# Text stage of a fused image and text encoder: another order of the work on all engines

**Trace summary.** How to read it: one execution, slowest core, us unless ns; L and a number is a source line. 1 busy time by engine, 2 the same in 40 slices (tenths; PEclk the granted TensorE clock), 3 DMA queues, 4 the chain that set the end, 5 groups by cost and what they waited for, 6 DMA issues and landing times. The chain is left out here.

```text
span 1965.2 us, 35921 instructions
## 1 busy us (share of the span) xinstructions
PE 1440.5 (73%) x10613; PEld 1084.0 (55%) x10613; DVE 1434.3 (73%) x3132; ACT 1247.0 (63%) x3008; POOL 449.0 (23%) x1032
## 2 busy tenths in 40 slices
PE   6888579888888728684444444428999959999967
PEld 6888467777777616462111111115555538888857
DVE  5777555566556648688999999978889857878840
ACT  2555433233333228597999999967999946777741
POOL 6111100000000000022333333334667610101100
PEclk9888789999999868896555555558999979999976
DMA  7666300000000013263111111112333362222200
GB/s 189 183 183 184 132 1 1 10 10 10 10 10 7 4 43 103 90 252 113 33 34 34 34 34 34 34 35 77 104 99 97 103 197 64 77 64 79 69 28 4
DMA packets 88257, 140.99 MB, mean 72 GB/s; under 512 B 12457, under 2 KB 69756, under 8 KB 88066
## 3 DMA queue, kind: packets, MB, share of 16 engines
q1 hardware_dynamic: 86049, 137.99, 24.0%
q0 software_dynamic: 1536, 1.90, 0.4%
q10 hardware_dynamic: 608, 0.31, 0.1%
HBM read 94.36 MB, written 45.80 MB: 71 GB/s over the span
## 5 line engine op out<-in xcount | busy, mean ns | idle before, releaser
L1346 PE MATMUL rw_ps<-rw_qk 32*128 32x273 bf16 x768 | 138.0, 404 | 231.5 <-DVE rw_sums L1381 139.0
L1415 ACT ACTIVATE rw_ps<-rw_ps,rw_nb 128x273 f32<-128x273 f32 x608 | 290.6, 524 | 15.4 <-POOL rw_nb L1313 14.1
L1374 DVE TENSOR_REDUCE rw_nm<-rw_ps 128x2 f32<-128x546 f32 x448 | 292.3, 696 | 10.8 <-PE rw_ps L1346 10.8
L1706 ACT ACTIVATE pr_e<-pr_ps 128x819 f32<-128x819 f32 x288 | 233.8, 854 | 33.5 <-PE pr_ps L1650 26.1
L1346 PEld LDWEIGHTS rw_ps<-rw_qk 32*128 32x128 bf16 x768 | 39.6, 99 | 329.9 <-DVE rw_sums L1381 154.1
L1782 DVE TENSOR_SCALAR pr_p<-pr_e 128x822 bf16<-128x822 f32 x288 | 175.6, 647 | 26.2 <-ACT pr_e L1706 14.2
L1415 ACT ACTIVATION_READ_ACCUMULATOR rw_ps<-rw_ps,rw_nb 128x1 f32 x608 | 164.1, 270 | 0.0
L1650 PE MATMUL pr_ps<-pr_q,raw_tiles 128*128 128x273 bf16 x864 | 151.6, 285 | 12.5 <-DMA pr_q<-kept_QK 12.1
L343 PE MATMUL im_psx<-im_weff,im_xt 120*128 120x193 f32 x784 | 145.1, 351 | 21.3 <-DMA im_xt<-in_xcol 20.6
L343 PEld LDWEIGHTS im_psx<-im_weff,im_xt 120*128 120x128 f32 x784 | 143.0, 207 | 22.1 <-DMA im_xt<-in_xcol 21.1
L1313 POOL TENSOR_TENSOR rw_nb<-rw_nm,c_sc 128x2 f32<-128x2 f32 x448 | 86.0, 194 | 268.4 <-DVE rw_nm L1374 268.4
(11 more groups left out here) (380 smaller groups left out, 3585.9 us busy)
## 6 DMA issues: line engine op xcount, KB each, us to landing
im_xt<-in_xcol SPq DMA_DIRECT2D x49, 480.0 KB, 10.7
kept_QK<-qk_qko SPq DMA_DIRECT2D x32, 411.0 KB, 2.8
rw_qk<-kept_QK SPq DMA_DIRECT2D x32, 411.0 KB
raw_tiles<-kept_QK SPq DMA_DIRECT2D x128, 51.4 KB, 1.8
pr_q<-kept_QK SPq DMA_DIRECT2D x32, 205.5 KB, 2.5
qz_yt<-kept_Y SPq DMA_DIRECT2D x32, 204.8 KB
out_hin<-kept_H SPq DMA_DIRECT2D x26, 252.0 KB, 3.2
out<-out_out SPq DMA_DIRECT2D x26, 252.0 KB, 3.0
```

Source lines behind the costliest of these rows:

```text
L1346: ins = pe.matmul(ps[:, bank + c, 0:N], qk[r, s, 0, g, t * 128:(t + 1) * 128], qk[r, s, 1, g, 0:N], start=True, stop=True)
L1374: v.tensor_reduce(nm[:, s, columns(pair)], ps[:, bank:bank + w, 0:N], AX.X, ALU.max, negate=True).then_inc(maxed, 1)
L1415: ins = act.activation(scores, scores, ACT.Exp, bias=nb[:, s, i:i + 1], scale=alpha, accum_out=zz[s][:, i:i + 1])
L1706: act.activation(e[:, w % 3, :, 0:N], ps[:, 3 * at:3 * at + 3, 0:N], ACT.Exp, scale=alpha).then_inc(exp_done[at], 1)
```

**Timings so far.**

| what | value |
|---|---|
| time, median of 3 | 1958.97 us (1951.82 to 1964.79) |
| profiled execution, its own time | 1966.95 us |
| its span | 1965.2 us |
| text stage | about 260 to 714 us of the span |
| one stretch of it, 450 to 500 us: TensorE busy | 44.5 us, granted clock 0.97 |
| same stretch: VectorE, ScalarE, GpSimd busy | 33.8, 19.1, 4.8 us |
| 464 to 472 us (hidden layer): TensorE busy, granted clock | 7.6 of 8 us, 0.82 |
| TensorE idle in 439.8 to 497 us before the turn of the attention output / before the output projection | 0.7 / 0.8 us |
| output projection, 16 matmul instructions, at 445.8 us and at 669.1 us | 4.5 us, 2.8 us |
| VectorE's addition of epsilon on 77x4 elements, beside GpSimd's 1.80 us addition of the output bias, and by itself | 1.77 us, 0.17 us |

**Reference program.**

```python
def _layer_norm(x, gamma, beta):
    mean = jnp.mean(x, axis=-1, keepdims=True)
    std = jnp.sqrt(jnp.mean((x - mean) ** 2, axis=-1, keepdims=True))
    return (x - mean) / (std + EPS) * gamma + beta
...
x = emb[tokens] + _pos_encoding(L, D, emb.dtype)
q = heads(x @ wq + bq)
k = heads(x @ wk + bk)
v = heads(x @ wv + bv)
scores = jnp.einsum('bhqd,bhkd->bhqk', q, k) / jnp.sqrt(jnp.asarray(dh, x.dtype))
weights = jax.nn.softmax(scores, axis=-1)
attn = jnp.einsum('bhqk,bhkd->bhqd', weights, v)
attn = attn.transpose(0, 2, 1, 3).reshape(B, L, D)
attn_out = attn @ wo + bo
h1 = _layer_norm(x + attn_out, gamma1, beta1)
ff = jax.nn.relu(h1 @ w1 + b1) @ w2 + b2
return _layer_norm(h1 + ff, gamma2, beta2)
```

**Patch.** All four engines go through the text stage in another order.

- TensorE: x and h1 are turned through banks 4 and 5 of the ring, so that 8 slots go by per use of it instead of 6. The turn of the next x follows the turn of the exponentials, its first query tile follows the product with the values, and its first key tile follows the turn of the attention output. The scores of the first half are made before the hidden layer, those of the second half after it. The product of the first half with the values goes to bank 7.
- ScalarE: takes the key tiles before the last two query tiles, moves the values from PSUM to a new buffer `vr`, and writes `yo` (scale and bias) in VectorE's place.
- GpSimd: adds the bias to the values (`vr` to `v`).
- VectorE: one subtraction of the maxima per half instead of four, one addition per two banks instead of two; the second layer norm of group n - 1 is cut into pieces that stand around the softmax of group n; its statistics of the output have their own buffers (`mv3`, `dn3`, `rs3`).

```diff
...
+                def with_bv(n):
+                    pool.wait_ge(vr_ready, n + 1)
+                    pool.tensor_tensor(v[:, :, :], vr[:, :, :], bv.unsqueeze(1).to_broadcast([NTXT, TG, D]), ALU.add
+                                       ).then_inc(v_ready, 1)
+
+                def output_root(g):
+                    pool.wait_ge(var_ready, g * 3 + 3)
+                    pool.tensor_tensor(rs3[:, :], dn3[:, :], C["nhalf"][0:NTXT, 0:TG], ALU.pow).then_inc(std_ready, 1)
+
+                def step(g, more):
+                    deviation(g * 3 + 1)
+                    if more:
+                        with_bo(g + 1)
+                        with_bv(g + 1)
+                    deviation(g * 3 + 2)
+                    output_root(g)
...
+
+                def take_values(n):
+                    act.wait_ge(v_mm, n + 1)
+                    act.activation(vr[:, :, :].rearrange("p (k b) d -> p k (b d)", k=2), ps[0:NTXT, 2:4, 0:2 * D], ACT.Copy
+                                   ).then_inc(vr_ready, 1)
...
+                def take_qkv(n):
+
+                    take_k(n, 3, 0)
+                    take_k(n, 4, 1)
+                    take_k(n, 5, 2)
+                    take_q(n, 6, 1)
+                    take_values(n)
+                    take_q(n, 7, 2)
...
-                    take_turned(2, a_turned, aT_ready, aT, n + 1)
-
-                take_turned(2, x_turned, xT_ready, xT, 1)
-                take_qk(0, 0)
-                attention(0)
-                with act.Fori(0, TGROUPS - 1) as g:
-                    take_turned(2, x_turned, xT_ready, xT, g + 2)
-                    take_qk(g * 12 + 6, 6)
-                    take_hidden(g)
-                    relu(g * 12 + 12, 12)
-                    attention(g + 1)
-                take_hidden(TGROUPS - 1)
-                relu(TGROUPS * 12 - 6, 6)
...
+                    if more:
+                        take_x(n + 1)
+                        take_q(n + 1, 2, 0)
+                    take_attention(n)
...
+                with act.Fori(0, TGROUPS - 3) as it:
+                    take_qkv(it + 2)
+                    hidden(it * 16 + 32)
+                    output(it)
+                    attention(it + 2, True)
...
+                def ring_turns(src, base):
+                    ring_free(base, 1)
+                    for k in range(2):
+                        turn(src, 4 + k, k).then_inc(ring_mm, 1)
+
+                def turn_x(n):
+                    pe.wait_ge(x_ready, n + 1)
+                    ring_turns(xg_all, ring(n))
+
+                def qk_tile(n, slot, kind, k):
+                    ring_tile([wqk[:, h, kind, k * 128:k * 128 + 128] for h in range(2)], xT, ring(n), slot)
+
+                def first_queries(n):
+                    pe.wait_ge(ring_taken, ring(n) + 2)
+                    qk_tile(n, 2, 0, 0)
+
+                def first_keys(n):
+                    if not (isinstance(n, int) and n == 0):
+                        pe.wait_ge(attn_ready, n * 2 - 1)
+                    qk_tile(n, 3, 1, 0)
+
+                def rest_of_qkv(n):
+                    qk_tile(n, 4, 1, 1)
+                    qk_tile(n, 5, 1, 2)
+                    qk_tile(n, 6, 0, 1)
+                    for b in range(TG):
+                        last = project(xT, wv, 2 + b // 2, b)
+                    last.then_inc(v_mm, 1)
+                    qk_tile(n, 7, 0, 2)
+
+                def scores(n, un):
+                    pe.wait_ge(ring_taken, ring(n) + (8 if un == 0 or (isinstance(n, int) and n == 0) else 16))
+                    if un == 0:
+                        pe.wait_ge(vr_ready, n + 1)
+                        if not (isinstance(n, int) and n == 0):
+                            pe.wait_ge(wo_used, n)
+                    for j in range(4):
...
+                def hidden(g, base):
                     pe.wait_ge(h1_ready, g + 1)
-                    turn(h1_all, 0, h1_turned)
-
-                def hidden(g, base, first):
-                    pe.wait_ge(h1T_ready, g + 1)
+                    ring_turns(h1_all, base)
+                    pe.wait_ge(ring_taken, base + 2)
                     for f in range(FT):
-                        ring_tile([w1[:, h, f * 128:(f + 1) * 128] for h in range(2)], h1T, base, f, first)
+                        ring_tile([w1[:, h, f * 128:(f + 1) * 128] for h in range(2)], h1T, base, 2 + f)
...
+                def attention(n, more):
+                    turn_exponentials(n, 0)
+                    turn_exponentials(n, 1)
+                    if more:
+                        pe.wait_ge(pT_ready, n * 2 + 1)
+                        turn_x(n + 1)
+                    values(n, 0)
+                    values(n, 1)
+                    if more:
+                        first_queries(n + 1)
                     pe.wait_ge(attn_ready, n * 2 + 2)
-                    turn(attn_all, 2, a_turned)
+                    turn(attn_all, 2, 0)
+                    turn(attn_all, 3, 1).then_inc(a_turned, 1)
+                    if more:
+                        first_keys(n + 1)
                     pe.wait_ge(aT_ready, n + 1)
                     for b in range(TG):
                         last = project(aT, wo, b // 2, b)
                     last.then_inc(wo_mm, 1)
 
+                def step(n, more):
+                    rest_of_qkv(n)
+                    scores(n, 0)
+                    hidden(n - 1, n * 16)
+                    scores(n, 1)
+                    pe.wait_ge(s_less_max, n * 2 + 1)
+                    second(n * 16 + 8)
+                    attention(n, more)
...
-                with pe.Fori(0, TGROUPS - 1) as g:
-                    turn_x(g + 1)
-                    qkv(g + 1, g * 12 + 6, 6)
-                    turn_hidden(g)
-                    hidden(g, g * 12 + 12, 12)
-                    scores(g + 1, g * 12 + 18)
-                    pe.wait_ge(s_less_max, g * 2 + 3)
-                    second(g * 12 + 18)
...
+                def less_max(n, un):
+                    s = ps[0:NTXT, 4 * un:4 * un + 4, 0:U * NTXT].rearrange("p j (c k) -> p j c k", c=U)
+                    ve.wait_ge(s_mm, n * 2 + (un + 1))
+                    chain(ve.tensor_reduce(mx[:, un, :, :], s, AX.X, ALU.max))
+                    ve.tensor_tensor(e[:, un, :, :, :], s, mx[:, un, :, :].unsqueeze(3).to_broadcast([NTXT, 4, U, NTXT]),
+                                     ALU.subtract).then_inc(s_less_max, 1)
...
+                def shift(g):
+
+                    ve.wait_ge(std_ready, g * 3 + 3)
+                    ve.scalar_tensor_tensor(out=nmr[:, :], in0=mv3[:, :, 0], scalar=-1.0, in1=rs3[:, :],
+                                            op0=ALU.mult, op1=ALU.mult).then_inc(nmr_ready, 1)
+
+                def first_norm(g, after):
+
+                    ve.wait_ge(wo_mm, g + 1)
+                    from_banks(xbo, r1).then_inc(wo_used, 1)
+                    ve.wait_ge(wo_used, g + 1)
+                    stats(r1, mv).then_inc(var_ready, 1)
+                    if after is not None:
+                        shift(after)
+                    normalize(r1, g * 3 + 1, h1n)
+                    chain(ve.tensor_tensor(h1n[:, :, :], h1n[:, :, :], wide(gam1), ALU.mult))
+                    ve.tensor_tensor(h1[:, :, :], h1n[:, :, :], wide(bet1), ALU.add).then_inc(h1_ready, 1)
...
-                def step(g, last):
-                    scores(g + 1)
-                    sums(g + 1)
-                    take_second(g)
-                    attention(g + 1, g * 3 + 2, last)
-                    output(g, g * 3 + 3)
-
...
+                def step(n, more, out):
+                    first_norm(n - 1, n - 2 if out else None)
+                    less_max(n, 0)
+                    if more:
+                        embed(n + 1)
+                    less_max(n, 1)
+                    if out:
+                        largest(n - 2)
+                    sums(n, 0)
+                    take_second(n - 1)
+                    sums(n, 1)
+                    second_norm(n - 1)
+                    second_scaled(n - 1)
+                    scale(n, 0)
+                    chain(ve.tensor_tensor(h1n[:, :, :], h1n[:, :, :], wide(gam2), ALU.mult))
+                    scale(n, 1)
+                    stored(n - 1)
+
...
```

More of the change, by code:

```diff
@@ L519, in _, with ring @@
                 sp.wait_ge(y_stored, 16 * B)
+            LAST = TGROUPS - 1
+            def ring(n):
+                return n * 16 - 8 if not (isinstance(n, int) and n == 0) else 0
             @block.gpsimd
@@ L562, in _ @@
                 act.wait_ge(kT_zeroed, 4)
[L564 to L579, removed]
@@ L581, in take_hidden, with take_ring, take_x @@
-                def take_hidden(g):
-                    take_turned(0, h1_turned, h1T_ready, h1T, g + 1)
-                def relu(base, first):
+                def take_ring(position, slot, k, dst):
+                    act.wait_ge(ring_mm, position + (slot + 1))
+                    R = (128, D2)[k]
```

(199 more changed lines are left out.)

115 lines of the change are left out of this document (46 added, 69 removed).

**Effect.** Run time went down by 3.0%.

The changed kernel takes 1904.58 us (median of 4, 1902.45 to 1907.55) against 1961.88 us before (median of 4, 1951.82 to 1967.92). The ratio is 0.970, 95% interval 0.967 to 0.974: 57 us less, with 51 to 65 us inside the interval.

What follows compares the result with a forecast made beforehand. TensorE was taken to set the text stage's pace. Waits of 4.6 us plus 1 us of clock, 5.6 us for seven periods, give 39 us, less about 1 us of tail: 1959 - 38 = 1921 us, range 1903 to 1940.

Steps and rivals of the forecast that it cites:

- The waits that go: Text stage, within a period: TensorE's waits total 6.6 us in the old order, of which 4.6 us go.
- What was to stay of the waits: TensorE per period: 0.8 us for h1T, 0.6 before the first scores, 0.6 before the second; 2 us stay.
- the layer norm of h1: Text stage: this norm, about 9 us, runs under the keys, values and first half of the scores.
- The clock term: TensorE's matmuls: fewer pauses raise the granted clock (hidden layer 8.1 us, 6.2 at full clock), saving 1 us per period.
- the denser matmuls: Text stage, feared: the clock falls more often under them; part of a case 3 us per period slower, 1980 us.
- The rival of the prediction: GpSimd's 1.8 us addition holds VectorE, h1 late, clock lower, ring waits: 3 us more per period, 1980 us; slower over 1%: 0.03.
- The longer tail: End of the text stage, where ScalarE now normalises the output: about 1 us taken off the saving.

**Why the prediction was right in its direction and short in its size.**

**The main cause.** The text stage ran at TensorE's pace, but for the stretch from each output projection to the values, which VectorE held up; the new order took away most of TensorE's standing still, and with that the low clock that the standing still had brought. Over seven periods the stage fell from 393.9 to 333.3 us: 37.9 us fewer without a matmul, and 22.7 us less busy time for the same matmuls as the granted clock went from 0.95 to 1.00. Of the parts that were undone one at a time the split of the scores counts most: with both halves of the scores put back behind the hidden layer the kernel took 1948.5 us instead of 1904.6, since TensorE then waited 3.8 us for h1 and 1.0 us for the maxima in every period, and was busy 2.7 us longer. With the next group's turned x, first query tile and first key tile put back behind the output projection it took 1935.1 us. The two parts cost 44 and 30 us when undone singly, more together than the 57 us of the whole change, as each makes the other worth more: once x and two tiles have moved ahead of the output projection, too little work stands before the turn of h1, and the first half of the scores fills that gap. The wait of 3.8 us for h1 did not exist in the periods of the kernel before. Against the kernel before, timed beside each, all but the split gained 16 us, and all but the early tiles 32 us. What VectorE's merged subtractions, the pieces of its second layer norm and ScalarE's early key tiles are worth was not measured by itself.

**The prediction forecast 38 us less and a time of 1921 us; 57 us less and 1904.6 us came, at the fast edge of the range of 1903 to 1940.** Two of its terms were too small, by 0.8 and 2.2 us a period.

**The waits that go, put at 4.6 us a period, were 5.4 us in the mean of seven periods, and 5.8 us in the five middle ones.** The prediction read TensorE's waits from one period, in which the wait for VectorE's values was 1.1 us. Over five periods it is 2.1 us in the mean and 2.8 us at most. In the period that was read TensorE had come late, as its clock had been 0.82 and the hidden layer took 8.1 us; where the layer ran at full clock, in 6.5 us, it waited 2.8 us. What held it was VectorE: from the output projection to the values VectorE worked through one row of both layer norms and the output, 21.2 us in each of four periods that were looked at, whatever TensorE's clock. The prediction named no such limit and took VectorE, at 60% busy, for an engine with room. Moving the values alone off that row, in the old order, removed this wait, but the whole time fell by only 3 us (1964.7 to 1961.3): the other waits stayed, and in the profiled execution, where the seven periods were 13.5 us shorter, 6 us were lost again at the two ends of the stage, most of them to a lower clock.

**What was to stay of the waits, 2.0 us, was right in its sum.** 0.6 us for the turned h1, 0.8 us before the first half of the scores and 0.6 us before the second were measured, where 0.8, 0.6 and 0.6 us had been forecast. The forecast that the layer norm of h1 would run under the keys, the values and the first half of the scores held too: the norm took 10.4 us where about 9 had been put, h1 was ready at 478.23 us, and its turn began at 478.70 us.

**The clock term, put at 1 us a period, was the step that failed by most.** Busy time per period fell by 3.6 us in the five middle periods (49.2 to 45.6) and by 3.2 us in the mean of seven. The prediction took the low clock of the hidden layer as its measure (and 6.2 us for it at full clock, where the traces have 6.48). That layer lay inside VectorE's row, where slow matmuls were hidden by the wait behind it; the costly dips lay behind the row, where scores or output projection ran slow and the way from the values to the next projection took 36.7 us instead of 33.4. And it assumed that only a part of the dips would go; from the second period on all of them went. The 3.2 us are TensorE's busy time, and not all of that was time of the kernel: a period before with the clock full behind the row took 54.6 us (21.2 and 33.4), and seven of these are 382 us, so by this estimate the low clock made the seven periods some 11 us longer, and the order of the work made up the other 49 of the 60.6 us. Nor did the denser matmuls lower the clock, as the prediction feared: with TensorE busy for 45.6 of 47.6 us it stayed at 1.00.

**That pauses bring the low clock was shown by putting pauses back.** With four idle copies of 1.3 us each on ScalarE in every period, once in one place and once spread over four, the changed kernel took 1958.5 and 1964.9 us, 54 and 60 us more, where the waits of TensorE had grown by 41 and 38 us. The granted clock in five periods was 0.94 and 0.96 against 1.00, and TensorE was busy 1.8 and 2.2 us longer in each. The Trainium skill, in "TensorE: Matmul & The Clock Gate", section "What's actually happening", says that the default state is throttled and that activity releases the throttle. The traces agree: the two levels are 1.2 and 2.4 GHz, 0.50 and 1.00 in the rows (0.50 in the kernel before from 900 to 1000 us, where TensorE was busy for 39 us), and the kernels that kept TensorE busiest, the changed one and the one with the values back on VectorE, had 1.00 throughout the middle periods. How much idling costs how much is left open: with the scores together TensorE stood idle 5.3 us a period and lost 2.7 us to the clock, with the one long pause 7.2 us and only 1.8 us.

**The rival of the prediction came in part, and cost nothing.** It feared that GpSimd's new addition would hold VectorE's operations beside it so that h1 comes late. The multiplication of h1 by gamma did take 2.07 us in the mean instead of 0.96 us, and 2.44 us where the addition of the values' bias ran beside it (474.44 to 476.43 us on GpSimd, 474.80 to 477.24 us on VectorE), and the addition of epsilon took 1.78 us beside the older one. But h1 was still ready 0.5 us before the first half of the scores was through. The Trainium skill, in "SBUF — State Buffer", section "SBUF: two separate sides", calls the port pair that the two engines share an exclusive lock which is held for the whole instruction; the delays of 1.5 and 1.6 us of these two operations, which began just behind GpSimd's, are in line with that. With the values back on VectorE, and so without that addition on GpSimd, the seven periods took 337.8 us, 4.5 us more than with it (the whole kernel 1912.7 us): the move is worth a little in the new order.

**The longer tail, put at 1 us, did not come.** From the last group's eviction of exponentials to the stage's last maximum it was 54.4 us against 54.6 us, so the 1 us that the prediction took off for it was not lost.

**What to carry to other kernels.**

Read waits over several periods, not over one, and look for the longest row of work that the other engine does without a break between receiving from TensorE and giving back: its share of busy time hides that it is a limit. Where TensorE sets the pace and is idle for an eighth of the time, removing the idle time can pay twice, once for itself and once for the clock; here TensorE waited 37.9 us less and was busy 22.7 us less. These two are a split of the gain and not two causes: by the estimate above, about half of the time that faster matmuls save would only have lengthened a wait in the old order. Work without a dependence on the waiting result (half of the scores, the next group's first tiles) is what to put into such a gap.

**What the runs showed of the hardware that was not expected.**

- A low clock is not bound to one long pause: with four pauses of at most 2.1 us in a period of 54.7 us, the hidden layer took 8.17 us where it took 6.48 us in the changed kernel.
- A dip costs nothing where the engine would wait behind it: in the kernel before, VectorE's row lasted 21.2 us both where TensorE's clock beside it was 0.92 (450.36 to 471.56 us) and where it was 1.00 (505.00 to 526.21 us); behind the row a clock of 0.91 instead of 1.00 made the way 3.3 us longer.
- In the changed kernel a multiplication of 77x768 elements on VectorE, beside an addition of the same size on GpSimd, took 2.44 us instead of 0.95 us.
